# Experts' down product in two 64-row halves, its weights copied to fixed addresses by VectorE

**Trace summary.** How to read it: one execution, slowest core, us unless ns; L and a number is a source line. 1 busy time by engine, 2 the same in 40 slices (tenths; PEclk the granted TensorE clock), 3 DMA queues, 4 the chain that set the end, 5 groups by cost and what they waited for, 6 DMA issues and landing times. The chain is left out here.

```text
span 1848.3 us, 44871 instructions
## 1 busy us (share of the span) xinstructions
PE 1422.5 (77%) x11754; PEld 1026.3 (56%) x11755; DVE 1305.4 (71%) x4195; ACT 774.6 (42%) x1835; POOL 1089.3 (59%) x1145
## 2 busy tenths in 40 slices
PE   3988888888873829999995377878788886777776
PEld 1655555555552529999894244545555554455554
DVE  5687887777767426444445477777777776999997
ACT  1555454454541115555553243444344344333332
POOL 2027777777776741111113777777777761788885
PEclk9999899898895969999997687788777778788787
DMA  4412222222212846666663222222222220000000
GB/s 173 112 29 67 63 62 61 61 62 61 61 53 103 235 115 191 192 189 189 190 193 104 61 65 65 63 65 65 62 65 65 62 61 7 10 15 17 14 17 21
DMA packets 231617, 155.53 MB, mean 84 GB/s; under 512 B 94209, under 2 KB 216450, under 8 KB 230658
## 3 DMA queue, kind: packets, MB, share of 16 engines
q0 software_dynamic: 28160, 57.73, 10.7%
q1 hardware_dynamic: 133106, 53.53, 10.7%
q10 hardware_dynamic: 70288, 43.52, 8.1%
HBM read 87.56 MB, written 67.11 MB: 84 GB/s over the span
## 5 line engine op out<-in xcount | busy, mean ns | idle before, releaser
L380 POOL DMA_INDIRECT rows<-rows_out,slot x384 | 370.3, 964 | 134.6 <-issue 106.6
L368 POOL DMA_INDIRECT rows_in<-to_send,slot x324 | 316.3, 976 | 105.6 <-issue 105.3
L449 PEld LDWEIGHTS pt_ps<-const_sb,probs 128*128 128x128 f32 x1024 | 118.6, 152 | 229.2 <-issue 224.6
L449 PE MATMUL pt_ps<-const_sb,probs 128*128 128x128 f32 x1024 | 180.2, 303 | 65.5 <-ACT probs_t L582 64.5
L659 DVE SCALAR_TENSOR_TENSOR x_all<-rows,weights,x_all 128x128 f32 (+1 forms) x384 | 133.0, 346 | 122.7 <-DMA rows<-rows_out,slot 120.2
L1247 POOL DMA_DIRECT2D xin<-rows_in x112 | 60.2, 538 | 248.6 <-issue 240.5
L853 DVE TENSOR_REDUCE neg_max<-score_ps 128x8 bf16<-128x512 f32 x256 | 169.4, 684 | 31.9 <-PE score_ps L416 31.2
L612 ACT ACTIVATE probs<-score_ps 128x512 f32<-128x512 f32 x256 | 142.9, 595 | 113.1 <-PE score_ps L426 108.9
L416 PE MATMUL score_ps<-k_sb,q_sb 64*64 64x512 f32 x1024 | 178.6, 776 | 0.0
L490 PE MATMUL b_ps<-v_sb,probs_t 128*64 128x18 f32 x4096 | 170.6, 217 | 6.5 <-ACT probs_t L602 0.2
L490 PEld LDWEIGHTS b_ps<-v_sb,probs_t 128*64 128x64 f32 x4096 | 145.7, 143 | 39.7 <-issue 22.5
(11 more groups left out here) (235 smaller groups left out, 3299.0 us busy)
## 6 DMA issues: line engine op xcount, KB each, us to landing
rows_out<-yout ACTq DMA_DIRECT2D x112, 256.0 KB, 2.8
xin<-rows_in SPq DMA_DIRECT2D x336, 64.0 KB, 2.0
cx<-in_ctx SPq DMA_DIRECT2D x256, 64.0 KB, 2.1
xin<-rows_in POOLq DMA_DIRECT2D x112, 64.0 KB, 2.6
rows<-rows_out,slot POOLq DMA_INDIRECT x384
rows_in<-to_send,slot POOLq DMA_INDIRECT x324, 2.2
x_all<-in_x SPq DMA_DIRECT2D x4, 1024.0 KB, 10.2
rows_in<-zeros ACTq DMA_DIRECT2D x4, 1024.0 KB, 5.8
```

Source lines behind the costliest of these rows:

```text
L368: pool.indirect_dma_start(M["rows_in"][:, :], bass.IndirectOffsetOnAxis(ap=slot[:, s.k % 4, j:j + 1], axis=0), to_send[:, s.k % 4, :], Non ...
L380: pool.indirect_dma_start(rows[:, s.k % 2, j, :], None, M["rows_out"][:, :], bass.IndirectOffsetOnAxis(ap=slot4[:, s.k % 4, j:j + 1], axis ...
L449: mm = pe.transpose(pt_ps[:, c, :], probs[:, (s.k - 1) % 2, (4 * r + c) * P:(4 * r + c + 1) * P], ident)
```

**Timings so far.**

- time, median of 3 runs: 1855.28 us (1850.4 to 1856.37)
- the profiled execution: its own time: 1849.97 us
- the profiled execution: its span: 1848.3 us
- expert phase: first transposes to last down products: about 678 to 989 us of the span
- 900 to 940 us: PE, PEld busy: 38.52, 36.34 of 40 us
- 900 to 940 us: DVE, ACT, POOL busy: 17.44, 22.88, 7.52 of 40 us
- 900 to 940 us: granted TensorE clock, DMA engines' share: 1.00, 0.65
- wait of SyncE's queue on the transposes, 850 to 950 us: 18.7 us, 35 times
- one `move_slots` on DVE: its three parts: 0.42 + 0.60 + 0.18 us

**Task.**

```python
h = silu(einsum('th,eih->eti', x, eg_w)) * einsum('th,eih->eti', x, eu_w)   # 64 experts, i = 64
routed = einsum('eti,ehi,te->th', h, ed_w, comb)                            # h = 128 features
```

**Patch.**

`wd_sb` is a new SBUF buffer with room for two steps of four experts' weights. VectorE reads the experts' numbers, and copies each tile's down weights to its half of the partitions at a fixed address. The down product contracts over 64 rows at a time. `ht_sb` has no zeros and is written in one copy. The output lies in two PSUM banks, one a half: ScalarE copies one, VectorE the other. The buffers `xt_ps` and `ht_ps` in PSUM become single. SyncE issues two of the four row loads of a step, GpSimd the other two (it was three and one). TensorE reads only the four numbers of the gate and up product.

```diff
-        ht_sb = sb("ht_sb", [P, 2, 4, P])
-        yout = sb("yout", [P, 4, 4, D])
-        xt_ps = ps("xt_ps", [P, 2, 4, P])
+        ht_sb = sb("ht_sb", [P, 2, 2, P])
+        wd_sb = sb("wd_now", [P, 2, 2, D])
+        yout = sb("yout", [P, 4, 2, 2, D])
+        xt_ps = ps("xt_ps", [P, 4, P])
...
-        ht_ps = ps("ht_ps", [P, 2, 4, P])
-        y_ps = ps("y_ps", [P, 2, 4, P])
+        ht_ps = ps("ht_ps", [P, 4, P])
+        y_ps = ps("y_ps", [P, 2, 2, 512])
+        halves = (slice(0, I), slice(I, P))
...
+        def experts(engine, g):
+            return load_values(nc, engine, M["experts_of"][0:1, bass.ds(g.mul(4), 4)], E - 1)
...
-                    for u, r in enumerate(first_rows[:3]):
+                    for u, r in enumerate(first_rows[:2]):
                         sp.dma_start(xin[:, s.k % 4, u, :], M["rows_in"][bass.ds(r, P), :])
...
-                    pool.dma_start(xin[:, s.k % 4, 3, :], M["rows_in"][bass.ds(first_rows[3], P), :])\
-                        .then_inc(last_in.at(s), 16)
+                    for u, r in enumerate(first_rows[2:], 2):
+                        pool.dma_start(xin[:, s.k % 4, u, :], M["rows_in"][bass.ds(r, P), :])\
+                            .then_inc(last_in.at(s), 16)
...
             def body(s):
                 b = s.k % 2
-                if not s.const:
-                    es = experts(s, 0, 8)
                 if lag(s, 2):
-                    gu_es = experts(s, 0, 4) if s.const else es[0:4]
+                    gu_es = experts(mybir.EngineType.PE, s.back(2))
...
-                    pe.wait_ge(xt_c.sem, xt_c.count(s.back(2)))
+                    pe.wait_ge(xt_c.sem, xt_c.count(s.back(1)))
...
-                    pe.wait_ge(ht_c.sem, ht_c.count(s.back(2)))
+                    pe.wait_ge(ht_c.sem, ht_c.count(s.back(1)))
...
-                    down_es = experts(s, 4, 4) if s.const else es[4:8]
                     pe.wait_ge(ht_c.sem, ht_c.count(s.back(1)))
-                    pe.wait_ge(y_c.sem, y_c.count(s.back(2)))
-                    for u, e in enumerate(down_es):
-                        mm = pe.matmul(y_ps[:, b, u, :], ht_sb[:, b ^ 1, u, :],
-                                       wd[:, bass.ds(e, 1), :].rearrange("p a d -> p (a d)"), start=True, stop=True)
+                    pe.wait_ge(wd_c.sem, wd_c.count(s.back(1)))
+                    for c in y_c:
+                        pe.wait_ge(c.sem, c.count(s.back(2)))
+                    for u in range(4):
+                        rows, c = halves[u % 2], P * (u // 2)
+                        mm = pe.matmul(y_ps[:, b, u % 2, c:c + P], ht_sb[rows, b ^ 1, u // 2, :],
+                                       wd_sb[rows, b ^ 1, u // 2, :], start=True, stop=True)
                     mm.then_inc(down.sem, 1)
...
-                    nc.scalar.activation(yout[:, s.k % 4, :, :], y_ps[:, b, :, :], ACT.Copy).then_inc(y_c.sem, 1)
+                    nc.scalar.activation(yout[:, s.k % 4, :, 0, :], y_ps[:, b, 0, 0:2 * D]
+                                         .rearrange("p (c d) -> p c d", d=D), ACT.Copy).then_inc(y_c[0].sem, 1)
...
                 move_slots(s, 0)
+                if lag(s, 3):
+                    dve.wait_ge(down.sem, down.count(s.back(1)))
+                    for u, e in enumerate(experts(mybir.EngineType.DVE, s.back(3))):
+                        rows = halves[u % 2]
+                        ins = v.tensor_copy(wd_sb[rows, b, u // 2, :],
+                                            wd[rows, bass.ds(e, 1), :].rearrange("p a d -> p (a d)"))
+                    ins.then_inc(wd_c.sem, 1)
...
-                    for odd in range(2):
-                        rows = slice(I * odd, I * odd + I)
-                        ins = v.tensor_copy(ht_sb[rows, b, odd:4:2, :], ht_ps[rows, b, 0:2, :])
-                    ins.then_inc(ht_c.sem, 1)
+                    v.tensor_copy(ht_sb[:, b, :, :], ht_ps[:, 0:2, :]).then_inc(ht_c.sem, 1)
                 move_slots(s, 2)
+                if lag(s, 4):
+                    dve.wait_ge(down.sem, down.count(s))
+                    dve.wait_ge(rows_out.at(s.back(3)), rows_out.count(s.back(3)))
+                    v.tensor_copy(yout[:, s.k % 4, :, 1, :], y_ps[:, b, 1, 0:2 * D].rearrange("p (c d) -> p c d", d=D))\
+                        .then_inc(y_c[1].sem, 1)
...
+            dve.wait_ge(M["wd_in"], 32)
             run_steps(dve, (8, T // 4, NG), LAST, body)
```

More of the change, by code:

```diff
@@ L1159, in _ @@
         sp.dma_start(M["first_rows"][0:1, :], M["tab_dram"][0:1, 0:NE_TILES]).then_inc(tab_in, 16)
-        for back in range(2):
-            sp.dma_start(M["experts_of"][0:1, 2 * back:2 * back + NE_TILES // 4, 4 * back:4 * back + 4],
-                         M["tab_dram"][1:2, 0:NE_TILES].rearrange("a (g u) -> a g u", u=4)).then_inc(tab_in, 16)
+        sp.dma_start(M["experts_of"][0:1, :], M["tab_dram"][1:2, 0:NE_TILES]).then_inc(tab_in, 16)
         sp.wait_ge(padded, 16 * E)
-        sp.wait_ge(tab_in, 48)
+        sp.wait_ge(tab_in, 32)
 def load_values(nc, engine, ap, most):
@@ L1210, in expert_phase @@
         idle_v = ctx.enter_context(nc.semaphore("idle_e"))
-        zeros_set = ctx.enter_context(nc.semaphore("zeros_set"))
-        rows_in = slots("rows_in_s", 0, 4, 48)
-        last_in = slots("last_in_s", 0, 4, 16)
+        rows_in = slots("rows_in_s", 0, 4, 32)
+        last_in = slots("last_in_s", 0, 4, 32)
         xt = ev("xt", 1)
@@ L1220, in expert_phase @@
         ht_c = ev("ht_c", 3)
+        wd_c = ev("wd_c", 3)
         down = ev("down", 4)
-        y_c = ev("y_c", 4)
+        y_c = [ev(f"y_c{a}", 4) for a in range(2)]
         rows_out = slots("rows_out_s", 5, 4, 16)
@@ L1274, in body @@
                     pe.wait_ge(last_in.at(s.back(1)), last_in.count(s.back(1)))
-                    pe.wait_ge(xt_c.sem, xt_c.count(s.back(2)))
+                    pe.wait_ge(xt_c.sem, xt_c.count(s.back(1)))
                     for u in range(4):
-                        mm = pe.transpose(xt_ps[:, b, u, :], xin[:, (s.k - 1) % 4, u, :], ident)
+                        mm = pe.transpose(xt_ps[:, u, :], xin[:, (s.k - 1) % 4, u, :], ident)
                     mm.then_inc(xt.sem, 1)
@@ L1280, in body @@
                     pe.wait_ge(hid_c.sem, hid_c.count(s.back(1)))
-                    pe.wait_ge(ht_c.sem, ht_c.count(s.back(2)))
+                    pe.wait_ge(ht_c.sem, ht_c.count(s.back(1)))
                     for u in range(0, 4, 2):
-                        mm = pe.transpose(ht_ps[:, b, u // 2, :],
+                        mm = pe.transpose(ht_ps[:, u // 2, :],
                                           hid[:, b ^ 1, u:u + 2, :].rearrange("p u i -> p (u i)"), ident)
@@ L1286, in body @@
                 if lag(s, 4):
-                    if s.const and s.s == 4:
-                        pe.wait_ge(M["wd_in"], 32)
-                        pe.wait_ge(zeros_set, 4)
-                    down_es = experts(s, 4, 4) if s.const else es[4:8]
                     pe.wait_ge(ht_c.sem, ht_c.count(s.back(1)))
-                    pe.wait_ge(y_c.sem, y_c.count(s.back(2)))
-                    for u, e in enumerate(down_es):
-                        mm = pe.matmul(y_ps[:, b, u, :], ht_sb[:, b ^ 1, u, :],
-                                       wd[:, bass.ds(e, 1), :].rearrange("p a d -> p (a d)"), start=True, stop=True)
+                    pe.wait_ge(wd_c.sem, wd_c.count(s.back(1)))
[5 more added lines that the diff above has]
+                                       wd_sb[rows, b ^ 1, u // 2, :], start=True, stop=True)
                     mm.then_inc(down.sem, 1)
@@ L1310, in body @@
                     act.wait_ge(gu.sem, gu.count(s.back(1)))
-                    nc.scalar.activation(xt_sb[:, b, :, :], xt_ps[:, b, :, :], ACT.Copy).then_inc(xt_c.sem, 1)
+                    nc.scalar.activation(xt_sb[:, b, :, :], xt_ps[:, :, :], ACT.Copy).then_inc(xt_c.sem, 1)
                 if lag(s, 4):
@@ L1314, in body @@
                     act.wait_ge(rows_out.at(s.back(3)), rows_out.count(s.back(3)))
-                    nc.scalar.activation(yout[:, s.k % 4, :, :], y_ps[:, b, :, :], ACT.Copy).then_inc(y_c.sem, 1)
+                    nc.scalar.activation(yout[:, s.k % 4, :, 0, :], y_ps[:, b, 0, 0:2 * D]
+                                         .rearrange("p (c d) -> p c d", d=D), ACT.Copy).then_inc(y_c[0].sem, 1)
                 if lag(s, 5):
-                    act.wait_ge(y_c.sem, y_c.count(s.back(1)))
+                    for c in y_c:
+                        act.wait_ge(c.sem, c.count(s.back(1)))
                     act.dma_start(M["rows_out"][bass.ds(s.back(5).mul(4 * P), 4 * P), :]
                                   .rearrange("(u p) d -> p u d", p=P),
-                                  yout[:, (s.k - 1) % 4, :, :]).then_inc(rows_out.at(s), 16)
+                                  yout[:, (s.k - 1) % 4, :, :, :].rearrange("p a c d -> p (a c) d")).then_inc(rows_out.at(s), 16)
             run_steps(act, (8, NG), LAST, body)
@@ L1372, in _ @@
```

(6 more changed lines are left out.)

**Effect.** Faster: a run takes 1.7% less time than it did.

The changed kernel takes 1822.58 us, the kernel before beside it 1852.84 us: a ratio of 0.9832, interval [0.9816, 0.9849]. That is 30 us less, or 1.7%.

What follows compares the result with a forecast made beforehand. The prediction took TensorE to bound the expert loop before the change and VectorE after it: 96 steps win 35 us, 13 early steps lose 14 us, net 21 us less, giving 1835 us, range 1806 to 1870 us.

Steps and rivals of the forecast that it cites:

- TensorE bounds the loop before: Expert loop of the kernel before: a step takes 2.76 us, and TensorE is 95% busy in it.
- About 0.3 us of a step are register reads and addresses: TensorE's queue in the expert loop: a step takes 2.76 us, 2.44 without register work, so about 0.3 us is that work.
- Halving the down product takes 0.5 us off TensorE, which alone would need some 2.1 us a step: Expert loop: eight passes cost 1.06 us; 64-row passes run side by side, 0.5 us less; TensorE alone needs some 2.1 us.
- VectorE becomes the limit, at 2.4 us a step: Expert loop after the change: VectorE's copies and product, with 0.15 us for waits and exposed loads, take 2.2 to 2.5 us.
- In the first 16 steps, which also move the slots, a step takes 3.6 us and not 2.5, a loss of 14 us: Start of the expert loop: VectorE also moves the slots, 1.2 us; 13 steps at 3.6 instead of 2.5 us lose 14 us.
- The sum: Whole kernel: 96 steps win 0.36 us each, 35 us; 13 early steps lose 14 us; net 21 us less, 1835 us.
- Two row loads on SyncE and two on GpSimd leave both with room: Row loads of a step in the expert loop: two and two loads leave SyncE and GpSimd with room; no size given.

**Why the prediction came out right, with several of its steps wrong.**

The forecast was 1835 us, 20 us faster than the 1855.28 us then on record; the change took 1822.58 against 1852.84 us, 30 us faster and within the stated range. The main cause of the gain is that TensorE's queue was rid of register work: it reads four experts' numbers a step where it read eight, and its down product has fixed addresses. With these two things alone (the choice of the down weights left out, four fixed experts in its place), and the old product over 128 rows, three-and-one loads and no weight copies, the kernel took 1825.03 us against 1857.64 us before, ratio 0.9831, the same as the whole change (0.9832).

**TensorE bounds the loop before: right.** A step of 2.77 us fell to 2.59 us when TensorE read four numbers in place of eight, and to 2.45 us when the down product also had fixed addresses. Apart from which experts' down weights were used, nothing else was touched in these two kernels.

**About 0.3 us of a step are register reads and addresses: right in size by luck, and only half of it counted.** 2.766 - 2.449 = 0.317 us, of which 0.175 for the four numbers and 0.142 for the addresses. The forecast had the figure from two of the phase's last down products, 2.44 us apart, in steps that it took to be without register work. They are not: around them TensorE's queue reads four numbers four times (source view of the kernel before, 982 to 988 us) and works out the addresses of both products.

```profile
L1169 PEldq TENSOR_LOAD <-experts_of x4: 334/486/640, 983.0 to 987.0; - x4
```

So that 2.44 agrees with the 2.449 us measured later is chance. Nor did the forecast use the figure: of TensorE's drop from 2.76 to 2.1 us it gave 0.5 to the halves and left 0.16 for fewer reads, where 0.32 of the 0.343 us came from the register work. And the half of the register work that stayed, four numbers and four addresses for the gate product, showed no gap behind the 128-row product at fixed addresses, so it cost nothing that can be seen. The Trainium skill gives a floor of about 600 ns for one such read ("DMA: Bandwidth & Descriptors", "Latency and other measured facts"). This trace doesn't bear that out as a floor: four numbers took TensorE 335 ns at the median in the kernel with the fixed 128-row product, 632 in the changed kernel, and eight took 846 before it; the measurement decides.

**Halving the down product takes 0.5 us off TensorE, which alone would need some 2.1 us a step: wrong.** This term was mis-sized: with fixed addresses, the halves brought the step from 2.449 to 2.423 us, 0.03 us. Passes of 64 rows do run two at a time: they start in pairs some 0.105 us apart, where passes of 128 rows start every 0.112 us one by one. Four pairs would need 0.42 us in place of 0.89. But some 0.45 us came back where the row count changes. 0.09 us lie ahead of the first pair (0.31 us from the transposes to it in place of 0.22), where TensorE's weight loading stood idle for 0.17 us before the first load of 64 rows. 0.10 us lie behind the first pair, and 0.15 us on average behind the last; so the product took 0.68 us. A last 0.10 us is in the gate product, 0.99 us in place of 0.89, where the second pass starts 0.21 us behind the first in place of 0.11. The forecast had nothing for this. The Trainium skill says that changing the tiling mode drains TensorE ("TensorEngine Tiling (Array Packing)", "Key Properties"). The trace agrees in that the idle time ahead of the 64-row product appears in every step (8.4 us, 50 times in 120 us) and only in kernels with that product; that the drain is its cause was not tested, and for the gate product the register work ahead of it is a rival, as that product took 0.99 us in the kernel before too.

**VectorE becomes the limit, at 2.4 us a step: wrong.** Without the four weight copies the steady step stayed at 2.421 us, against 2.423. With them TensorE was busy 39.98 of 40 us and VectorE 34.40, which is 2.08 us a step. A weight copy did cost what was forecast, 0.24 us, but back to back VectorE's operations start some 0.08 us sooner than the rows' durations say (rows of 0.42 us start 0.34 apart), and 0.15 us of the forecast's sum were for waits and exposed reads, so that the sum was too high. So the step's 2.4 us was hit by two errors that offset each other: TensorE was taken too fast, VectorE too slow.

**In the first 16 steps, which also move the slots, a step takes 3.6 us and not 2.5, a loss of 14 us: wrong.** VectorE does set the pace there, but a step took 2.85 us, and in the kernel before it took 2.79 and not 2.5. The forecast added up rows again: one such step's VectorE rows are 3.37 us together and took 2.90 (703.44 to 706.34 us).

**The sum.** Steady steps gained 0.343 us where 0.36 was forecast: 32 us. The first 16 were to cost 14 us; they cost about 1 us against the kernel before, though 6 us against a kernel without the copies (2.45 us a step). Most of the gap between the 20 us forecast and the 30 measured is this term. The halves gave some 94 x 0.026 = 2.4 us, less than the 6 us that their copies cost, so together they gave nothing: in single profiles the phase took 289.6 us from its first gate product to the first gather behind it, and 286.3 us with the product over 128 rows of four fixed experts. A kernel that keeps the 128-row product and copies the right weights for it was not run.

**Two row loads on SyncE and two on GpSimd leave both with room: right, and not needed.** With three loads on SyncE and one on GpSimd put back, the changed kernel took 1826.57 us against 1857.64 us before, ratio 0.9834.

**What to carry to other kernels.**

Where TensorE's operands are addressed at run time, look at the register reads and address arithmetic of a step beside TensorE's busy time: here half of them cost 0.32 of 2.77 us, though TensorE looked 95% busy, and the other half cost nothing that shows once the first was gone. When a change mixes a new shape with less register work, run the two apart before crediting the shape, and price the switch between shapes as well as the shape. And an engine's own pace is better read from a stretch in which it is never idle than from a sum of its rows.

**What was not expected of the hardware.**

The read of the same four numbers from the same table takes TensorE's queue very different times, at the median: 335 ns with a 128-row down product at fixed addresses, 701 ns when that product used the registers, 632 ns in the changed kernel from 740 to 940 us, 334 ns in the same kernel's first steps (700 to 735 us), and 340 ns in it without the weight copies and VectorE's own reads. So fixed addresses alone don't make it short; what does stays open. GpSimd's and SyncE's reads also vary (316 to 785 ns and 295 to 736 ns in the changed kernel), while VectorE's stayed between 339 and 355 ns in the steady steps.

The granted clock rose at different times at the start of the phase. In the kernel before, it was at 2.4 GHz from 684 to 686 us, and the second gate product's eight passes took 1.15 us, at 684.05. In the changed kernel it was still at 1.2 GHz from 686 to 688 us: the second gate product took 2.07 us, at 683.73, and the third 1.75, at 687.42. From the first gate product to the first store it took 13.0 us in place of 11.3. TensorE's first work, four transposes, came at 678.5 and 678.2 us. It isn't tied to the change: the changed kernel with eight numbers read had its second gate product at 1.15 us, as before, and the kernel before with four numbers for both products had even its third at 2.07 us. Why was not looked into.
